# Latent attention: the softmax denominator taken from DVE sums of the two key halves

## What was changed

For the twelve groups q = 1 to 12, DVE adds the two key halves of the exponentials in the new `key_sums` (two additions of 128 x 512 for each group, between `context` of the group before and the next maxima). PE then runs the product with ones once over the sums, 4 matmuls in place of 8, after a wait for both additions. The sums live in the space of HN. Groups 0 and 13 to 15 stay as they were. The normalization that writes HN later waits for the last group that reads the sums.

```diff
--- before.py
+++ after.py
@@ -1944,7 +1944,7 @@
             NP, NQ = B * MH // 2, B * MH // 4
             SP, SQ = 6, 4
             with Phase() as ph:
-                s = ph.sem(STATS + "nx nx_t nx_hi nx_lo nx_mr ln_nb mk_in mkf mkg mk ln_norm tr_done tr_hi tr_lo sel_z sel kb_hi kb_lo qp q_hi q_lo sc mxd m_hi m_lo mt mt_c "
+                s = ph.sem(STATS + "es nx nx_t nx_hi nx_lo nx_mr ln_nb mk_in mkf mkg mk ln_norm tr_done tr_hi tr_lo sel_z sel kb_hi kb_lo qp q_hi q_lo sc mxd m_hi m_lo mt mt_c "
                            "st ex pv rec ctx c_hi c_lo proj res")
                 H2H = ph.sb("H2H", [P, KC, TOK], F32R)
                 H2L = ph.sb("H2L", [P, KC, TOK], F32R)
@@ -1958,6 +1958,8 @@
                 QH = ph.sb("QH", [P, 8, S], F32R)
                 QL = ph.sb("QL", [P, 8, S], F32R)
                 E = ph.sb("E", [P, 4, 2, 2, S])
+                ES = HN[:, :, :].rearrange("p (a b) s -> p a b s", a=2)
+                SUMMED = range(1, 13)
                 mx = ph.sb("mx", [P, 2, 2, 2, 2])
                 rin = ph.sb("rin", [P, S])
                 CT = ph.sb("CT", [P, 2, S])
@@ -2069,13 +2071,18 @@
                                 pe.wait_ge(s["ctx"], q)
                             else:
                                 pe.wait_ge(s["tr_lo"], KC)
-                            for part in range(3):
+                            for part in range(2 if q in SUMMED else 3):
                                 o = PS[:, XY, part * S:part * S + S] if part < 2 else PS[:, DEN, 0:S]
                                 for kt in range(2):
                                     for i in range(4):
                                         left = CTN[:, 2 * j + kt, 32 * part:32 * part + 32] if part < 2 else ones1[:, 0:32]
                                         m = pe.matmul(o[32 * i:32 * i + 32, :], left, E[:, (2 * q + i // 2) % 4, i % 2, kt, :],
                                                       start=kt == 0, stop=kt == 1, skip_group_check=True)
+                            if q in SUMMED:
+                                pe.wait_ge(s["es"], 2 * (q - SUMMED[0]) + 2)
+                                for i in range(4):
+                                    m = pe.matmul(PS[32 * i:32 * i + 32, DEN, 0:S], ones1[:, 0:32], ES[:, i // 2, i % 2, :],
+                                                  start=True, stop=True, skip_group_check=True)
                             m.then_inc(s["pv"], 1)
 
                         def output(q):
@@ -2177,11 +2184,12 @@
                                 split_hi()
                             if n % 2 and n >= 3:
                                 context_hi((n - 3) // 2)
-                            if 26 <= n < 26 + TT:
-                                if n == 26:
+                            if 0 <= n - 2 * SUMMED[-1] - 2 < TT:
+                                if n == 2 * SUMMED[-1] + 2:
+                                    act.wait_ge(s["pv"], SUMMED[-1] + 1)
                                     act.wait_ge(s["ln_nb"], 2)
                                     act.wait_ge(s["mk"], NT)
-                                t = n - 26
+                                t = n - 2 * SUMMED[-1] - 2
                                 act.activation(HN[:, t, :], XS[:, t, :], ACT.Identity, bias=nbias[:, t:t + 1], scale=rstds[:, t:t + 1]).then_inc(s["nx"], 1)
                         context_hi(NQ - 1)
                         act.wait_ge(s["nx_t"], 1)
@@ -2217,6 +2225,15 @@
                             v.tensor_copy(cols[:, :, :, 0:4], rows).then_inc(s["m_hi"], 1)
                             v.wait_ge(s["m_hi"], q + 1)
                             v.tensor_tensor(cols[:, :, :, 4:8], rows, cols[:, :, :, 0:4].bitcast(F32), ALU.subtract).then_inc(s["m_lo"], 1)
+
+                        def key_sums(q):
+                            v.wait_ge(s["ex"], 2 * q + 2)
+                            if q == SUMMED[0]:
+                                v.wait_ge(s["mk"], NT)
+                            else:
+                                v.wait_ge(s["pv"], q)
+                            for n in range(2 * q, 2 * q + 2):
+                                v.tensor_tensor(ES[:, n % 2], E[:, n % 4, :, 0, :], E[:, n % 4, :, 1, :], ALU.add).then_inc(s["es"], 1)
 
                         def context(q):
                             v.wait_ge(s["pv"], q + 1)
@@ -2269,6 +2286,8 @@
                                 split_lo()
                             if n % 2 and n >= 3:
                                 context((n - 3) // 2)
+                            if n % 2 and n // 2 in SUMMED:
+                                key_sums(n // 2)
                             if n % 2 == 0 and n >= 4:
                                 context_lo((n - 4) // 2)
                             if n >= 12 and n % 8 == 4:
```

## What the kernel has to compute

```python
kv_rope = kv_c * cos[None] + _rotate_half(kv_c) * sin[None]
q_r = jnp.einsum('bshq,hqr->bhsr', q_big, W_qr)
k_r = jnp.einsum('bld,hdr->bhlr', kv_rope, W_kr)
scores = jnp.einsum('bhsr,bhlr->bhsl', q_r, k_r)
attn = jax.nn.softmax(scores, axis=-1)
ctx_c = jnp.einsum('bhsl,bld->bhsd', attn, kv_rope)
...
x = x + jnp.tanh(g_xattn[1]) * _L1_xattn_ref(_layernorm(x, axis=-1), ctx_512, ...)
```

## Baseline

| what | value |
|---|---|
| median of three runs | 1134.09 us (1133.38 to 1139.06) |
| the profiled execution's own time | 1135.15 us |
| its span in the profile | 1133.4 us |
| PE busy over the span | 1016.6 us (90%) |
| DVE busy over the span | 708.4 us (63%) |
| ACT busy over the span | 482.0 us (43%) |
| the stage: exponentials (L2156), first and last start | 571.5 and 720.9 us |
| 600 to 700 us: PE, DVE, ACT busy | 100.00, 67.48, 36.14 us |
| 600 to 700 us: granted clock | 1.00 |
| `maxima` on PE (L2042), two starts in a row | 643.79, 653.79 us |

### Its profile

The page is one execution under the profiler, slowest core; times in us unless marked ns, Lnnn a source line. Parts: engine busy times, 40 slices in busy tenths (PEclk is TensorE's granted clock), DMA queues, the critical chain, the costliest instruction groups (busy, mean ns, idle before and its releaser), DMA issues. The chain is left out here.

```text
span 1133.4 us, 23254 instructions
## 1 busy us (share of the span) xinstructions
PE 1016.6 (90%) x9292; PEld 832.1 (73%) x9292; DVE 708.4 (63%) x1737; ACT 482.0 (43%) x863; POOL 195.1 (17%) x167
## 2 busy tenths in 40 slices
PE   9979989979998899989799999795798899889997
PEld 5747777867777687878678887684696777678786
DVE  1567778877884565565556766557646667554644
ACT  1447777723343335434233333344342434334443
POOL 4100000020001233434330000032101001133341
PEclk9989999989996899999989999967798999889999
DMA  9500000000001122322000000010100000032332
GB/s 325 201 2 3 2 1 2 2 2 2 3 18 34 50 83 86 109 91 89 8 2 2 2 2 2 1 38 1 38 1 1 3 2 21 31 98 82 98 99 70
DMA packets 17707, 48.29 MB, mean 43 GB/s; under 512 B 3072, under 2 KB 5248, under 8 KB 17472
## 3 DMA queue, kind: packets, MB, share of 16 engines
q1 hardware_dynamic: 17600, 46.80, 12.7%
HBM read 45.61 MB, written 1.05 MB: 41 GB/s over the span
## 5 line engine op out<-in xcount | busy, mean ns | idle before, releaser
L1661 POOL TENSOR_TENSOR p_WML<-p_raw,p_WMH 128x768 fp32r<-128x768 f32 x56 | 103.8, 1854 | 161.6 <-ACT p_WMH L1775 156.1
L1811 ACT ACTIVATE p_AHI<-p_A 128x512 fp32r<-128x512 f32 x62 | 39.2, 632 | 167.7 <-DVE p_A L1898 167.6
L1898 DVE TENSOR_TENSOR p_A<-p_A,PS 128x512 f32<-128x512 f32 x62 | 42.6, 688 | 81.0 <-PE PS L1707 80.2
L1350 ACT ACTIVATE p_E<-PS 128x768 f32<-128x768 f32 x64 | 51.7, 807 | 90.7 <-PE PS L1207 90.7
L1454 DVE TENSOR_REDUCE p_mx<-PS 128x2 f32<-128x512 f32 x64 | 44.1, 689 | 54.5 <-PE PS L1171 54.4
L744 PE MATMUL PS<-p_FT,p_PTS 128*128 128x128 f32 x512 | 63.8, 278 | 12.1 <-DVE XNS L934 10.8
L744 PEld LDWEIGHTS PS<-p_FT,p_PTS 128*128 128x128 f32 x512 | 60.0, 192 | 17.3 <-DVE p_PTS L976 15.9
L1902 DVE TENSOR_TENSOR p_ALO<-p_A,p_AHI 128x512 fp32r<-128x512 f32 x62 | 44.8, 723 | 43.3 <-ACT p_AHI L1811 43.3
L83 PE MATMUL PS<-p_WMH,p_AHI 128*128 128x256 f32 x224 | 63.1, 282 | 3.5 <-DVE p_ALO L1902 3.3
L85 PE MATMUL PS<-p_WMH,p_ALO 128*128 128x256 f32 x224 | 62.6, 279 | 0.0
L84 PE MATMUL PS<-p_WML,p_AHI 128*128 128x256 f32 x224 | 62.5, 279 | 0.0
(11 more groups left out here) (523 smaller groups left out, 3302.3 us busy)
## 6 DMA issues: line engine op xcount, KB each, us to landing
p_raw<-in_moe SPq DMA_DIRECT2D x56, 448.0 KB, 3.3
p_fr<-in_fold SPq DMA_DIRECT2D x16, 480.0 KB, 4.4
p_raw<-in_wpack SPq DMA_DIRECT2D x8, 416.0 KB, 5.7
p_early_raw<-in_moe SPq DMA_DIRECT2D x6, 448.0 KB, 3.2
CP<-in_consts SPq DMA_DIRECT2D x1, 1725.0 KB, 9.8
XS<-in_x SPq DMA_DIRECT2D x1, 1024.0 KB, 14.6
W2R<-in_ffn SPq DMA_DIRECT2D x4, 256.0 KB, 3.5
p_W3R<-in_ffn SPq DMA_DIRECT2D x4, 256.0 KB, 3.3
```

The lines of the kernel that those rows point to most:

```text
L1350: act.activation(E[:, n % 4], PS[:, ST:ST + 2, 0:384], ACT.Exp, scale=scale).then_inc(s["ex"], 1)
L1661: g.tensor_tensor(WML[:, n % RING, :], raw[:, i % RAW, 0:SEL], WMH[:, n % RING, 0:SEL].bitcast(F32), ALU.subtract).then_inc(s["w_lo"], 1)
L1898: v.tensor_tensor(A[:, b, :], A[:, b, :], PS[:, GS_BANK, :], ALU.mult).then_inc(s["ag"], 1)
```

## Forecast, written ahead of the run

The prediction took PE to bound the stage: 12 x 0.34 = 4.1 us less, minus about 0.6 for two late groups, gave 3.5 us saved and 1130.6 us, with a range of 1127.5 to 1136.

## Measured

The edit saved 0.62% of the run time.

| | before | after |
|---|---|---|
| first measurement, median | 1134.09 us (1133.18 to 1139.06, 5 runs) | 1126.22 us (1125.42 to 1128.09, 5 runs) |
| ratio, 95% interval | | 0.9938 (0.9917 to 0.9960) |
| larger second measurement, median | 1133.43 us (1130.85 to 1145.97, 23 runs) | 1129.01 us (1124.97 to 1135.69, 12 runs) |
| ratio, 95% interval | | 0.9958 (0.9934 to 0.9983) |
| span of the first profile | 1133.4 us | 1126.3 us |

A forecast was written before the change was run, and what follows sets the result against it.

The forecast's parts named there:

- PE bounds the stage, and a group repeats every 10.0 us.: From 600 to 700 us PE is busy throughout at a granted clock of 1.00; a head group repeats every 10.0 us.
- Eight fewer records save 0.4 us a group, 4.9 us over twelve.: PE's halved product with ones drops eight records of about 0.05 us: 0.4 us a group, 4.9 us over twelve.
- The two additions cost 1.2 to 1.35 us of DVE time a group and are in time.: DVE's two 128x512 additions take 1.2 to 1.35 us a group, ending about 651.75, before PE wants them at 652.6.
- The DVE chain takes back 0.05 to 0.1 us in each group and 0.6 us for two late groups behind a residual addition, 1.4 us in all.: PE's maxima transposition waits for DVE's later query split: 0.05 to 0.1 us lost each group, about 0.6 for two late groups.
- Two groups behind a residual addition run 0.3 us late.: Behind a residual, DVE runs about 0.3 us late, so two late groups lose about 0.6 us together.
- Net 3.5 us.: Over the twelve groups, 12 x 0.34 = 4.1 us less, minus about 0.6 for two late groups: 3.5 us saved.
- The range.: Whole kernel time between 1127.5 and 1136 us, around the predicted 1130.6 us.
- The strongest rival forecast: DVE's work or PE's wait for sums sets the period: about 0.4 us lost a group, 1139 us; slower's chance 0.08.

## Afterwards

### Why the kernel became faster, and why the forecast missed

**The main cause.** The change makes the kernel about 4.8 us faster (ratio 0.9958, 0.9934 to 0.9983, with 12 runs of the kernel after and 23 of the one before). PE bounds the latent attention and now does 4 matmuls with ones in a head group in place of 8, so the group repeats every 9.56 us in place of 10.00. The stretch in which the twelve changed groups lie took 119.26 us and takes 114.40 us. With the shorter product alone, no additions, it took 114.07 us; with the additions alone 119.26 us; with neither, but the change's semaphore and later wait, 119.27 us.

**What each step of the forecast came to.** The forecast was 1130.6 us, 3.5 us saved; the first measurement was 1126.22 us, 7.9 us saved. Of the 4.4 us between them 1.4 lie in the twelve groups and 3.0 outside.

- *PE bounds the stage, and a group repeats every 10.0 us.* Right: PE was busy in all 100 us from 600 to 700, and shortening its work shortened the period by as much.
- *Eight fewer records save 0.4 us a group, 4.9 us over twelve.* The mechanism was right, the size a little small: the period went from 10.00 to 9.56 us, and the shorter product alone saved 5.19 us over the twelve groups. The step had divided the length of the two products, with the last one's drain taken off, by the 48 records, 0.05 us each. Taken from start to start, the 32 records of the values fill 652.82 - 651.06 = 1.76 us in the trace of before, 0.055 us each, and the 8 records that went were worth 0.44 / 8 = 0.055 us each.
- *The two additions cost 1.2 to 1.35 us of DVE time a group and are in time.* Right: 1.28 us for the two, 0.68 each, done 1.07 us before PE needs them. The forecast left them 0.85 us, as it had PE at the ones at 652.6 and the trace has 652.82. The Trainium skill, "VectorE: DVE Perf Modes", section "The TRN2 errata", gives 691 ns for a fp32 addition of 512 elements; the trace agrees within 8 ns, at 683 ns.
- *The DVE chain takes back 0.05 to 0.1 us in each group and 0.6 us for two late groups behind a residual addition, 1.4 us in all.* This is the step that failed inside the groups, by size. The chain took back 0.33 us in all, and only in the first changed group, where PE had started the values 0.93 us late, waiting for the context, and then waited 0.30 us for the query split. In the steady groups it took nothing. Counted from the scaling by the denominators (649.86 before, 645.30 after), the query split ended at 3.00 us before and at 3.35 us after; the forecast had 3.45. It had added up durations, but back to back DVE starts the split 1.13 us behind a maxima reduction that lasts 1.22. PE's maxima start at 3.50 us, 0.15 us behind the split, and 0.15 us is also the delay seen in such a pair when PE does wait (591.28 to 591.43). So the chain ties with PE.
- *Two groups behind a residual addition run 0.3 us late.* Before, one did, behind the first residual addition, by a gap of 0.26 us put down to issue; behind the second DVE was on time. The four profiles of kernels without the additions all have this gap, and the four with them have none, so that it cost nothing here. Why it goes away is not shown. As the chain has nothing in hand, the estimate is that it would have cost about 0.3 us had it stayed; that it did not is luck.
- *Net 3.5 us.* In the profiles the groups gave 4.86 us. That alone makes about 1129.2 us from 1134.09, which would have lain inside the forecast range of 1127.5 to 1136.
- *The range.* It missed the first median, 1126.22 us, by 1.3 us, for time outside the changed groups to which the forecast gave no term. In the first pair of profiles 2.2 us of the gap of 7.1 lie ahead of the first changed instruction, where the kernel before had part of 560 to 580 us at the lower clock (a dip) and the changed one had not. With more runs the changed kernel measured 1129.01 us, and its profile had that same dip, 6.86 us from the first to the second transposition of the maxima where it had been 4.77. Of the eight profiles five have the dip (both of before, one of the change, the shorter product alone, the semaphore and the later wait alone) and three have not (one of the change and the two others with additions). One and the same program fell on both sides, so it is not a property of the program alone. Whether the additions make it rarer is not settled: the four profiles without them all have it, of the four with them one, and what stood between cause and effect would have to act before the first addition runs. Take from each median what the profiles show in the groups, and what is left against the kernel before is -3.0 and +0.4 us for the change, -2.4 with the additions alone, -1.6 with a third addition, -1.1 with the shorter product alone and +1.1 with the semaphore and the later wait alone. The first 7.9 us hold the largest of these remainders. What sets them stays open.

The clock fell at one place in one profile of the changed kernel and not in the other. The Trainium skill, "TensorE: Matmul & The Clock Gate", section "What's actually happening", states that the window in which the chip watches TensorE's activity runs free of the kernel's start, so that the moment at which the clock changes differs between runs of the same kernel. The two profiles agree with this; that it is the cause of the dip's coming and going is not shown.

**How near it came to nothing.** The strongest rival forecast was that the DVE chain becomes the loop that sets the period. It does so with one more addition: a third of the same size made the group 10.15 us in place of 9.56, an exposed 0.59 us, and the kernel 1134.73 us, ratio 1.0001 (0.9975 to 1.0027) to the kernel before. DVE is then busy for 82.8 of 100 us, so it is not a lack of DVE time: it is the order. Scaling, additions, maxima reduction and query split stand in one line ahead of PE's next maxima.

### What to carry to other kernels

When PE is the bound and its order is fixed, count its matmuls from start to start. Of the engine that takes over the work ask not how busy it is, but which of its later instructions PE waits for next, and how much it has in hand. Here the query split ended 0.93 us ahead of PE's maxima (652.86 to 653.79). PE's shorter work took 0.43 of it. The additions moved the split's end by 0.35, after its idle time of 0.75 had absorbed most of them. What was left was 0.15, the delay from a DVE instruction's end to the PE instruction that waits for it. A gain of half a per cent is better read from the length of the changed stretch between two landmarks in the traces, which repeated within 0.02 us, than from five runs: the median of five runs of the changed kernel was 2.8 us under that of twelve later ones.

### What the runs showed of the hardware

The stretch of the twelve groups, at a granted clock of 1.00 throughout, took 119.26, 119.26, 119.26 and 119.27 us in four executions of three programs and 114.40 and 114.42 us in two of another. The scatter lay outside: up to the third transposition of the maxima, the same work took from 581.71 to 588.30 us in the eight profiles, and from the sixteenth to the end from 418.0 to 420.9 us (420.7 from 712.73 us in before, 418.0 from 712.03 us in the second profile of the change). Where the clock was low, the same transposition showed 0.69 us for 0.41 to 0.44.

DVE's f32 additions of 128x512 last 0.68 us and follow each other at 0.60; PE took up the work that waited for DVE 0.14 to 0.16 us after DVE's instruction had ended (588.62 to 588.76, 591.28 to 591.43, 652.68 to 652.84).
